# Reordering the head of an attention-and-experts kernel: loads, weight split, statistics

**Profile.** How to read it: one execution, slowest core, us unless ns; L and a number is a source line. 1 busy time by engine, 2 the same in 40 slices (tenths; PEclk the granted TensorE clock), 3 DMA queues, 4 the chain that set the end, 5 groups by cost and what they waited for, 6 DMA issues and landing times.

```text
span 1054.8 us, 27850 instructions
## 1 busy us (share of the span) xinstructions
PE 991.2 (94%) x8961; PEld 765.1 (73%) x8961; DVE 786.5 (75%) x2194; ACT 755.5 (72%) x1379; POOL 601.0 (57%) x530
## 2 busy tenths in 40 slices
PE   4799999999999999999987899999999999999998
PEld 2477777777777777777765677777777777777776
DVE  4577777777877787777776677777777777777775
ACT  2477777777787777777766577777777777777776
POOL 5424353443525344353422678877788777787775
PEclk9899999999999999999999799999999999999999
DMA  3544445344453534445340465445554555544553
GB/s 98 136 110 105 123 99 128 91 119 112 98 134 96 120 101 109 123 99 127 82 112 4 167 188 160 152 162 184 188 158 151 163 184 188 160 152 161 184 188 115
DMA packets 68814, 140.52 MB, mean 133 GB/s; under 512 B 11760, under 2 KB 18608, under 8 KB 68784
## 3 DMA queue, kind: packets, MB, share of 16 engines
q1 hardware_dynamic: 68080, 139.94, 46.9%
q10 hardware_dynamic: 704, 0.20, 0.1%
HBM read 79.52 MB, written 9.96 MB: 85 GB/s over the span
## 4 chain that ended last, share of the span: by engine, by line
PE 67%; DVE 13%; issue 6%; ACT 5%; DMA 5%; SPq 3%; DVEq 1%; ACTq 0%; POOL 0%
PE bank L1042 10%; PE bank L1044 8%; PE bank L1043 8%; PE bank L1304 6%; PE bank L1091 6%; PE bank L1082 5%; PE bank L1074 5%; PE bank L1108 5%; PE bank L1094 5%; ACT bank L646 3%; SPq L272 2%; DMA spread<-comb_rows 2%; DVE scaled_h L987 2%; PE bank L1146 2%; DVE t_lo L792 2%
## 5 line engine op out<-in xcount | busy, mean ns | idle before, releaser
L470 POOL TENSOR_TENSOR scaled_lo<-scaled_h,scaled_hi 128x512 fp32r<-128x512 f32 x192 | 245.4, 1292 | 107.7 <-ACT scaled_hi L636 107.3
L646 ACT ACTIVATE bank<-bank,b_col 128x512 f32<-128x512 f32 x256 | 169.6, 663 | 113.9 <-PE bank L1044 112.0
L405 POOL TENSOR_TENSOR rstd<-var_eps,pow_half 128x4 f32<-128x4 f32 x32 | 32.6, 1019 | 293.6 <-DVE var_eps L715 293.6
L1042 PE MATMUL bank<-t_hi,w_hi 128*128 128x512 f32 x448 | 194.7, 435 | 3.6 <-DVE t_lo L728 2.5
L987 DVE TENSOR_TENSOR scaled_h<-bank,spread 128x512 f32<-128x512 f32 x192 | 132.0, 688 | 88.3 <-ACT bank L646 58.0
L1043 PE MATMUL bank<-t_lo,w_hi 128*128 128x512 f32 x448 | 178.3, 398 | 0.0
L1044 PE MATMUL bank<-t_hi,w_lo 128*128 128x512 f32 x448 | 178.1, 398 | 0.0
L740 DVE TENSOR_REDUCE row_max<-bank 128x8 bf16<-128x1024 f32 x128 | 155.9, 1218 | 27.9 <-PE bank L1074 27.9
L548 ACT ACTIVATE prob<-bank 128x1024 f32<-128x1024 f32 x128 | 131.0, 1024 | 38.4 <-PE bank L1082 38.3
L734 DVE TENSOR_TENSOR qk_parts<-bank,qk_parts 128x512 bf16<-128x512 f32 x128 | 88.3, 690 | 77.5 <-ACT qk_parts L525 77.5
L525 ACT ACTIVATE qk_parts<-bank 128x512 bf16<-128x512 f32 x128 | 76.7, 599 | 83.7 <-PE bank L1044 79.8
(11 more groups left out here) (117 smaller groups left out, 2111.1 us busy)
## 6 DMA issues: line engine op xcount, KB each, us to landing
spread<-comb_rows SPq DMA_DIRECT2D x128, 512.0 KB, 5.4
stack<-qk_parts SPq DMA_DIRECT2D x384, 128.0 KB, 2.4
xres<-in_x_dram SPq DMA_DIRECT2D x32, 256.0 KB, 2.8
out_dram<-result SPq DMA_DIRECT2D x32, 256.0 KB, 6.4
comb_t<-comb_rows SPq DMA_DIRECT2D x64, 32.0 KB, 1.8
comb_rows<-comb_parts SPq DMA_DIRECT2D x32, 48.0 KB, 1.6
stack<-max_t SPq DMA_DIRECT2D x64, 4.0 KB
w_raw<-in_L_ffn_w_dram SPq DMA_DIRECT2D x1, 512.0 KB
```

The source lines that it names most:

```text
L470: nc.gpsimd.tensor_tensor(scaled_lo[:, e % RING_H, :], scaled_h[:, e % RING_H, :], scaled_hi[:, e % RING_H, :].bitcast(F32), ALU.subtract) ...
L646: nc.scalar.activation(hidden(e), hidden(e), ACT.Gelu, bias=b1_col[:, e:e + 1]).then_inc(act_ready, 1)
L1042: nc.tensor.matmul(dst, lhs_hi, rhs_hi, start=True, stop=False)
```

**Starting point.**

- median of 3 runs: 1052.21 us
- the profiled execution's own time: 1056.76 us
- its span: 1054.8 us
- TensorE matmul busy: 991.2 us, 94% of the span
- VectorE, ScalarE, GpSimd busy: 75%, 72%, 57%
- TensorE matmul busy in 0 to 14, 14 to 22, 22 to 32, 32 to 50 us: 1.34, 6.33, 6.25, 13.40 us
- TensorE matmul busy in 50 to 67 us: 17.00 us
- issue of the first tokens, and first VectorE instruction on them: 0.75 us, 5.23 us
- `w_lo` on VectorE, 128x1024: 1.23 us from 11.02 us
- twelve issues of the first group's stacks: 21.68 to 29.58 us
- GB/s of the DMA in the four slices of 1.875 us from 30.0 us: 149, 325, 186, 0

**Task.**

```python
x = x + attention(_ln_c(x), ...)      # x: (1, 128, 128, 128), float32
t = x as (128*128, 128) tokens
t = t + moe(_ln_t(t), router_w, w1, b1, w2, b2)

def attention(msa, ...):
    x = layernorm(msa) * ln_gamma + ln_beta
    Q, K, V = x @ Wq, x @ Wk, x @ Wv        # 8 heads of 32
    G = sigmoid(x @ Wg + bg)
    attn = softmax(einsum("bsihd,btihd->bihst", Q, K) / sqrt(32))
    vals = G * einsum("bihst,btihd->bsihd", attn, V)
    return vals @ Wo + bo

def moe(tokens, ...):                        # 8 experts, the 2 best by softmax of the router's logits
    out = tokens
    for e in range(8):
        out += combine[:, e] * (gelu(tokens @ w1[e] + b1[e]) @ w2[e] + b2[e])
    return out
```

**Change tried.** The first tokens are issued alone: SyncE issues the attention's weights, and ScalarE the small vectors, only when they have landed. `w_lo` is computed on GpSimd behind a semaphore of its own (`w_lo_ready`), and TensorE waits for that. On VectorE the second group's statistics stand ahead of the first group's `t_lo`, and the third group's behind the second group's `t_lo` and the router's split. The bias `bo` is added to the first group's tokens inside the second group's `norm`. SyncE issues the expert weights behind the second group's stacks.

```diff
             load(0, 0)
+            sp.wait_ge(x_in[0], 16)
             for n, w in enumerate((Wq, Wk, Wv, Wg)):
                 sp.dma_start(wqkvg[:, n, :], w).then_inc(wqkvg_in, 16)
...
             build_stacks(0, 0, STACK_DMAS)
 
-            sp.wait_ge(dve_setup, DVE_SETUP_P1)
+            place_maxima(0, 0, act_read.prologue("MT01"))
+            sp.wait_ge(ring_dve, dve_read.prologue("Q1"))
+            build_stacks(1, 0, STACK_DMAS)
+            sp.wait_ge(w_lo_ready, 1)
             sp.dma_start(w1_raw[:, :, :], w1.rearrange("e c f -> c e f")).then_inc(moe_in, 16)
             sp.dma_start(w2_sb, w2.rearrange("e f c -> f e c")).then_inc(moe_in, 16)
             for row in (0, EXPERTS, P // 2, P // 2 + EXPERTS):
                 sp.dma_start(b2_raw[row:row + EXPERTS, :], b2).then_inc(moe_in, 16)
-            place_maxima(0, 0, act_read.prologue("MT01"))
-            sp.wait_ge(ring_dve, dve_read.prologue("Q1"))
-            build_stacks(1, 0, STACK_DMAS)
...
                 nc.gpsimd.tensor_tensor(tokens, tokens, rows(beta_rows[:, :]), ALU.add).then_inc(xn_ready, 1)
+                if isinstance(it, int) and it == 0:
+                    add_bo(xres[:, 0:COLS, :])
                 add_bo(cols)
 
             deviation(0, 0, NORM_STEPS)
+            pool.wait_ge(w_hi_ready, 1)
+            nc.gpsimd.tensor_tensor(w_lo[:, :, :], wqkvg[:, :, :], w_hi[:, :, :].bitcast(F32), ALU.subtract).then_inc(w_lo_ready, 1)
             pool.wait_ge(small_in, 16 * 4)
             pool.wait_ge(xn_ready, 1)
-            add_bo(xres[:, 0:COLS, :])
             norm(0, 1)
...
         def _(act):
+            act.wait_ge(x_in[0], 16)
             act.dma_start(gamma_rows[:, :], ln_gamma.partition_broadcast(P)).then_inc(small_in, 16)
...
-            def split_weights():
+            def negate_gate_bias():
 
                 nc.vector.tensor_scalar(minus_bg[:, :], bg_col[:, :], -1.0, None, ALU.mult).then_inc(dve_setup, 1)
-                dve.wait_ge(w_hi_ready, 1)
-                nc.vector.tensor_tensor(w_lo[:, :, :], wqkvg[:, :, :], w_hi[:, :, :].bitcast(F32),
-                                        ALU.subtract).then_inc(dve_setup, 1)
...
             layernorm_stats(0, 0)
             norm_first()
-            split_weights()
-            input_lo(act_read.prologue("XT'"), 0)
+            negate_gate_bias()
             dve.wait_ge(xn_ready, 1)
             layernorm_stats(0, 1)
+            input_lo(act_read.prologue("XT'"), 0)
             for item in ("Q0'", "K1'", "K0'", "Q1'"):
                 project_qk(item[:2], 0, act_read.prologue(item))
+            input_lo(act_read.prologue("XT"), 1)
+            split_router()
             dve.wait_ge(xn_ready, 2)
             layernorm_stats(1, 0)
-            input_lo(act_read.prologue("XT"), 1)
-            split_router()
...
             transpose_input(0)
-            pe.wait_ge(dve_setup, DVE_SETUP_P1)
+            pe.wait_ge(w_lo_ready, 1)
             pe.wait_ge(ring_dve, dve_read.prologue("XT'"))
             feature_item("Q0", 0)
```

More of the change, by code:

```diff
@@ L199, in metaformer_block @@
         minus_in = sem("minus_in")
-        w_hi_ready, dve_setup, pe_setup = sem("w_hi_ready"), sem("dve_setup"), sem("pe_setup")
+        w_hi_ready, w_lo_ready, dve_setup, pe_setup = sem("w_hi_ready"), sem("w_lo_ready"), sem("dve_setup"), sem("pe_setup")
         expert_lo_ready = sem("expert_lo_ready")
@@ L243, in metaformer_block @@
         NORM_STEPS = 4
-        DVE_SETUP_P1, DVE_SETUP_ALL = 2, 9
+        DVE_SETUP_P1, DVE_SETUP_ALL = 1, 8
         block = ctx.enter_context(nc.Block())
```

**Effect.** The kernel now needs 1.1% more time.

The changed kernel took 1064.22 us (median of 6 runs, 1061.88 to 1065.78) against 1052.66 us (1051.07 to 1055.06) for the kernel before, run beside it: a ratio of 1.0109, 95% interval 1.0094 to 1.0124. It is 11.5 us slower.

A forecast was written before the change was run, and what follows sets the result against it. The prediction took an unbroken chain of waits from the head to the end as the bound. It summed 1052.2 us before, 0 for the start and 3.6 for the expert weights to 1055.8 us, range 1052.8 to 1058.6.

The forecast's parts named there:

- the weights at 3.6 us: Expert weights' issues ahead of the second pair of maxima: 3.1 to 4.1 us on the chain, taken as 3.6 us.
- the start at nothing: Head up to the first projection: earlier tokens and the moved low part change nothing, 0 us in the sum.
- The first projection stays at 13.75 us, within 0.7 us: Head: weights' high part stays near 9.9 us, low part ready near 13.5, tokens' low part near 13.6; first projection unmoved.
- GpSimd takes 2.1 to 2.6 us over the low part: Head: weights' low part moves from VectorE (1.23 us) to GpSimd, about 2.1 to 2.6 us, ready near 13.5 us.
- the forecast's other step: VectorE in the head: second statistics (1.9 us) fill the removed subtraction's place, so the tokens' low part stays near 13.6 us.
- The expert weights cost 3.1 to 4.1 us through the second pair of maxima: Behind the second stacks: six issues (3.1 us) and 1 MB ahead of the maxima, landing at 51.6 to 52.5, not 48.4.
- The second group's tokens come about 1.5 us earlier, but gain nothing, since TensorE waits for the first stacks: Ahead of the first scores: tokens 1.5 us earlier, but the first stacks' twelve issues end at 29.6 us; no gain.
- Nothing later gives it back: After the second pair of maxima: the delay of 3.1 to 4.1 us stays on the chain to the end.

**Why the prediction was wrong.**

The direction was right and most of the size was missed: 1055.8 us was forecast, with 1052.8 to 1058.6, and 1064.2 us came. The main cause of the outcome is the place of the expert weights: with them put back alone in the changed kernel it took 1058.45 us instead of 1064.22 (ratio to before 1.0046 instead of 1.0109), and moving them alone in the kernel before cost a ratio of 1.0075 (1.0047 to 1.0102). The rest is the start: taking out the waits for the first tokens gained 3 to 4 thousandths, and with GpSimd's low part and the new order of statistics kept, 1.5 thousandths remain (1.0005 to 1.0026). The forecast had the weights at 3.6 us and the start at nothing. In the traces the scores that need the second pair of maxima come 11.55 us later: 4.57 us from the start, 2.07 us from a slow stretch behind the first scores, 4.91 us from the weights. So more than half of what was missed is the start.

- **"The first projection stays at 13.75 us, within 0.7 us": this step failed.** It began at 18.21 us. Two terms were missing: the small vectors, and the block told under the next point. The small vectors: ScalarE issued them at 0.75 to 2.2 us and now at 3.5 to 4.9, since it waits for the tokens too. VectorE needs all four, the last landed at 11.9 us instead of 9.6, and the 1.74 us won on the tokens became 4.23 us of idle time. The chain of waits of before began with just these DMAs: `bo_rows`, 7.40 us from its issue at 2.17 us, then the multiplication by gamma at 9.59. The forecast followed the weights and left them out. With both waits taken out the first projection began at 16.31 us.
- **"GpSimd takes 2.1 to 2.6 us over the low part": right (2.34 us), but it was counted as free for VectorE.** While GpSimd ran, VectorE's instruction stood still: 2.80 us for a multiplication of 0.69; with the tokens' waits taken out, 2.31 us instead of 0.16 for one on two columns; with the low part held back, 1.50 us instead of 0.17 for one on four. This agrees with the Trainium skill, page "SBUF — State Buffer", section "Who interferes with whom", by which a VectorE instruction with two SBUF inputs, or in a two-port mode, and a GpSimd instruction that reads SBUF exclude each other for a whole instruction. That the statistics, with one input, ran at their usual 0.87 us beside GpSimd agrees with it as well. Moving 1.23 us of work off VectorE so blocked VectorE for 2.1 us. With the tokens' waits taken out, the forecast's other step failed as well, that the second group's statistics only fill the freed place and leave the tokens' low part near 13.6 us: behind the blocked instruction they held it until 15.48 us.
- **"The expert weights cost 3.1 to 4.1 us through the second pair of maxima": the mechanism was right, the size was short.** The six issues took 3.3 us and the pair behind 1 MB took 3.6 us to the scores instead of 2.0. That is 4.9 us, where the forecast had 3.1 us for the issues and at most 1.0 us for the 1 MB, which came to 1.6. It is in line with the Trainium skill, page "DMA: Bandwidth & Descriptors", section "Queues, rings and completion order", that each DMA engine takes its descriptors in ring order: all of these are on SyncE's queue. That putting the weights back gained more than 4.9 us goes with TensorE's clock: behind 5.20 us of idle time the scores took 1.03 us, and with the weights put back and 0.39 us of idle time 0.62. By the traces the next two loads came 5.6 and 6.6 us sooner, where the scores themselves came 4.1. This is no missing term of the forecast: the kernel before ran at the lower clock there too (1.03 us behind 2.01 us of idle time), and from these scores to the next load it took 4.66 us, as the changed kernel did.
- **"The second group's tokens come about 1.5 us earlier, but gain nothing, since TensorE waits for the first stacks": nothing was gained, but the tokens did not come earlier.** They were normalized at 23.42 us instead of 21.33, since the first group's were late. TensorE's idle time ahead of the first scores grew from 2.62 to 4.89 us. What this turned into was not foreseen: a mean granted clock of 0.62 from 32 to 50 us, where it was 0.94. In the traces, the stretch from the first scores to the last issue of the second stacks took 16.95 us instead of 14.88. That this adds 2 us to the end is not shown: with the third group's statistics alone moved, such a stretch appeared and the time stayed (ratio 0.9997), and in its trace two slow stretches of the kernel before were gone; that this is why it stayed is read from one trace of each.
- **"Nothing later gives it back": right as far as the traces show.** The loss is 11.55 us at 60 us and 11.05 at the load of the attention's last group, and the medians differ by 11.5 us. The two profiled spans differ by 8.3, but the kernel before's profiled execution was 4.1 us over its median.

What stays open: how the last 1.5 thousandths divide between GpSimd's low part and the second group's statistics, which were not run apart (in the trace without the tokens' waits, 0.36 us of `t_lo`'s delay behind `t_hi` is the block and 1.70 us the statistics); how the weights' 4.9 us divide between the place of the issues and the 1 MB in front, for which there are only the traces' 3.3 and 1.6 us; and what in the time comes from the slow stretch of 2 us behind the first scores.

**What to carry to other kernels.**

A bulk transfer that nobody waits for belongs where its issuing engine is idle, not behind the last urgent issue: what counts is which small, urgent DMA comes next on that queue. Before a load is serialized to speed up one input, look for the other inputs of the same consumer: here the tokens came 1.7 us sooner and the last of the small vectors, which their normalization waits for, 2.3 us later. Work moved to GpSimd is not free for VectorE: see first what VectorE does meanwhile, here 1.23 us saved against 2.1 us blocked.

**What the runs showed of the hardware.**

- A VectorE instruction on 128x2 elements took 2.31 us instead of 0.16 beside a GpSimd subtraction of 2.44 us; both ended together. With the subtraction moved, one on 128x4 took 1.50 us instead of 0.17. It goes the other way too: in the kernel before, GpSimd's addition of `bo` on 128x512 took 2.22 us beside VectorE's 1.23 us subtraction, and 1.28 us when alone.
- TensorE's granted clock fell from the level of 2.4 GHz to 1.2 GHz behind idle times of 1.00, 2.01, 4.13, 4.89 and 5.20 us, and, after a few matmuls, behind 3.43 and 1.61 us; not behind 2.62, 1.48 and 0.39 us. Length alone does not decide it; matmuls of 512 columns took 0.63 us at the lower level and 0.40 at the upper.
- The first projections took 0.63 us as well (in the kernel before from 14.31 us to 16.65), although the profile gives a granted clock of 1.00 there.
- Executions of one head differ: the first projection began at 13.75 us in the kernel before, and at 14.23 and 14.65 us in two kernels whose program is the same up to there; in two kernels with the changed head at 18.21 and 18.35 us.
